# Reordering a two-batch attention and product-key FFN kernel: first-batch coefficients and up-projection moved, own-key pieces merged, last multiplies in halves

### What does this kernel compute?

```python
q = heads(concat([ctx, LN(x)]) @ Wq, 32); k, v = heads(LN(x) @ Wk, 8), heads(LN(x) @ Wv, 8)
ssm_k, ssm_v = heads(ctx @ Wsk, 8), heads(ctx @ Wsv, 8)
# causal windows: 64 keys back on the ssm part, 32 on the other; ALiBi slopes; D = 8
wei = softmax(where(mask, q @ [ssm_k, k].T / sqrt(8) + bias, -inf))
x = x + tanh(g_xattn) * (wei @ [ssm_v, v]) @ Wo
# product-key FFN on y = LN(x): 4 heads, 2 halves of 128 keys, top 8 of each, top 8 of the 64 sums
s1, i1 = top_k(y_q1 @ keys1.T, 8); s2, i2 = top_k(y_q2 @ keys2.T, 8)
score, pick = top_k(s1[:, None] + s2[None, :], 8)       # expert = i1 * 128 + i2, of E = 2048
hidden = silu(y @ e_down[expert]) * relu(score)
x = x + tanh(g_ffn) * hidden @ e_up[expert]
```

### What was edited?

- In TensorE's stream the coefficients of the first batch are made in two parts, one ahead of the transposition of the second batch's normalised rows, one behind its sub-key scores. They use PSUM banks 0 and 1 in turn. In VectorE's stream the multiplies follow them.
- The first up-projection comes in one piece ahead of the second batch's coefficients, with eight warming products behind it instead of ahead and five more between the halves of these coefficients. Two warming products in the second batch's attention go.
- The two pieces of the first block's own keys become one of 64 keys.
- The last two multiplies of the second batch are each done in halves, by experts, and so is its up-projection.
- The first batch's output projection comes ahead of the second batch's key projections, and the second batch's by some hidden groups earlier; VectorE's order follows.

```diff
--- before.py
+++ after.py
@@ -190,7 +190,7 @@
         att_ps = [banks[:, 2, :], banks[:, 6, :]]
         fq_ps = [[banks[:, 3, :], banks[:, 2, :]], [banks[:, 2, :], banks[:, 3, :]]]
         sims_ps = [[[banks[:, 3, :], banks[:, 6, :]], [banks[:, 2, :], banks[:, 7, :]]], [[banks[:, 2, :], banks[:, 6, :]], [banks[:, 3, :], banks[:, 7, :]]]]
-        coef_ps = [banks[:, 0, :], banks[:, 1, :], banks[:, 6, :], banks[:, 7, :]]
+        coef_ps = [[banks[:, i, :] for i in (0, 1, 0, 1)], [banks[:, i, :] for i in (0, 1, 6, 7)]]
         up_ps = [banks[:, 2, :], banks[:, 3, :]]
 
         x_loaded = per_batch(sem, "x_loaded")
@@ -444,11 +444,10 @@
             nc.scalar.activation(silu_table[:, :], half_neg[:, :], ACT.Silu)
             silus(0, (0,))
             o_t_copy(1)
-            silus(0, (1, 2))
+            silus(0, (1, 2, 3))
             xn2_copy(1)
             fq_copy(1)
             sims_copy(1)
-            silus(0, (3,))
             silus(1, range(4))
 
         @block.vector
@@ -625,23 +624,24 @@
                         att_normalise(1, 0)
                         att_normalise(1, 1)
                     dve.wait_ge(hot1_made, 2 * b + half + 1)
-                    if b == 0 and half == 1:
-                        att_residual(1)
-                        ffn_stats(1)
                     for part in range(3):
                         last = weighed(v, b, half, part)
                         if b == 0 and (half, part) == (1, 0):
+                            att_residual(1)
+                            ffn_stats(1)
+                        elif b == 0 and (half, part) == (1, 1):
                             ffn_norm(1)
                             v.tensor_tensor(hot2[b][:, qs], numbers(iota2, NK), paired(ib[:, 1, :], half, NK), ALU.is_equal)
                     last.then_inc(hots_ready, 1)
 
-            def activations(b):
+            def activations(b, cs, experts=range(NI1)):
 
                 dve.wait_ge(hs_ready, 4 * b + 4)
-                for c in range(4):
+                first, end = experts[0], experts[-1] + 1
+                for c in cs:
                     dve.wait_ge(coef_filled, 4 * b + c + 1)
-                    h = hs[b][:, :, :].rearrange("p a (j g) -> p a j g", j=4)[:, :, :, c * 8:c * 8 + 8]
-                    v.tensor_tensor(h, coef_ps[c].rearrange("p (g j a) -> p a j g", j=4, a=NI1), h, ALU.mult).then_inc(act_ready, 1)
+                    h = hs[b][:, first:end, :].rearrange("p a (j g) -> p a j g", j=4)[:, :, :, c * 8:c * 8 + 8]
+                    v.tensor_tensor(h, coef_ps[b][c].rearrange("p (g j a) -> p a j g", j=4, a=NI1)[:, first:end], h, ALU.mult).then_inc(act_ready, 1)
 
             def ffn_residual(b):
 
@@ -667,10 +667,10 @@
             maxima(0, 3)
             max_parts(0, 1)
             less_copy(0, 1)
-            q_spread(1, 0)
             dve.wait_ge(gates_ready, 1)
             att_normalise(0, 0)
             att_normalise(0, 1)
+            q_spread(1, 0)
             o_t_rest(0)
             q_spread(1, 1)
             att_residual(0)
@@ -688,14 +688,17 @@
             names = top_names(0, *ranks_of)
             top_places(0, *names)
             one_hots(0)
+            activations(0, (0, 1))
             best = top_halves(1)
             pairs = top_pairs(1, best)
+            activations(0, (2, 3))
             ranks_of = top_best(*pairs)
             names = top_names(1, *ranks_of)
-            activations(0)
             top_places(1, *names)
             one_hots(1)
-            activations(1)
+            activations(1, (0, 1))
+            activations(1, (2, 3), range(NI1 // 2))
+            activations(1, (2, 3), range(NI1 // 2, NI1))
             ffn_residual(0)
             ffn_residual(1)
 
@@ -836,7 +839,7 @@
 
                 if n:
                     return [(0, NEAR, n, near_at(n)[0], 0)]
-                return [(QB * i, QB, m, far_at(m)[0], NEAR) for i, m in enumerate(FAR)] + [(KB + QB * a, QB, 0, QB * a, KB + QB * a) for a in range(NSRC)]
+                return [(QB * i, QB, m, far_at(m)[0], NEAR) for i, m in enumerate(FAR)] + [(KB, KB, 0, 0, KB)]
 
             def near_free(b, p):
 
@@ -993,14 +996,14 @@
 
             def coefficients(b, cs=range(4)):
 
-                if b == 0:
-                    pe.wait_ge(sims_ready, 4 * B)
                 for c in cs:
                     if c % 2 == 0:
                         pe.wait_ge(hots_ready, 2 * b + c // 2 + 1)
-                    if b:
-                        pe.wait_ge(act_ready, c + 1)
-                    to = coef_ps[c].rearrange("p (g n) -> p g n", g=8)
+                    if b and c >= 2:
+                        pe.wait_ge(sims_ready, 4 * B)
+                    elif b or c >= 2:
+                        pe.wait_ge(act_ready, c + 3 if b else c - 1)
+                    to = coef_ps[b][c].rearrange("p (g n) -> p g n", g=8)
                     for gi in range(8):
                         gg = 8 * c + gi
                         for part in range(3):
@@ -1011,7 +1014,11 @@
             def up_project(b, groups=range(NI1)):
                 if b == 0 and 0 in groups:
                     pe.wait_ge(up_loaded, 16)
-                pe.wait_ge(act_ready, 4 * b + 4)
+                    pe.wait_ge(sims_ready, 4 * B)
+                if b == 0:
+                    pe.wait_ge(act_ready, 4)
+                else:
+                    pe.wait_ge(act_ready, 8 if groups[-1] < NI1 // 2 else 10)
                 for a in groups:
                     last = nc.tensor.matmul(up_ps[b][:, 0:HID], hs[b][:, a, :], up_sb[:, a, :], start=(a == 0), stop=(a == NI1 - 1))
                 if NI1 - 1 in groups:
@@ -1039,16 +1046,15 @@
             times_v(0, 0)
             times_v(0, 1)
             outputs(0, 0)
+            outputs(0, 1)
             project_q(1, (0,))
-            outputs(0, 1)
+            transpose_o(0)
             project_q(1, (1,))
+            project_o(0)
             project_k(1, 0)
-            transpose_o(0)
             project_k(1, 1)
-            project_o(0)
-            keep_warm(2, banks[:, 1, :])
+            transpose_xn2(0)
             max_both(1, 0)
-            transpose_xn2(0)
             max_alone(1, 2)
             query(0)
             sub_keys(0)
@@ -1068,29 +1074,28 @@
             hidden(0, 0, (0, 1))
             outputs(1, 1)
             hidden(0, 0, (2, 3))
-            hidden(0, 1)
             transpose_o(1)
-            hidden(0, 2, (0, 1))
+            hidden(0, 1, (0, 1, 2))
             project_o(1)
-            hidden(0, 2, (2, 3))
-            hidden(0, 3, (0, 1))
+            hidden(0, 1, (3,))
+            hidden(0, 2)
+            coefficients(0, (0, 1))
+            hidden(0, 3)
             transpose_xn2(1)
-            hidden(0, 3, (2, 3))
             query(1)
             sub_keys(1)
+            coefficients(0, (2, 3))
             hidden(1, 0)
             hidden(1, 1)
             hidden(1, 2)
-            coefficients(0)
             hidden(1, 3)
+            up_project(0)
             keep_warm(8, up_ps[1])
-
-            up_project(0, range(11))
             coefficients(1, (0, 1))
-            up_project(0, range(11, 14))
+            keep_warm(5, up_ps[1])
             coefficients(1, (2, 3))
-            up_project(0, range(14, NI1))
-            up_project(1)
+            up_project(1, range(NI1 // 2))
+            up_project(1, range(NI1 // 2, NI1))
 
 
 def constants():
```

### What does the profiler show before the change?

One profiled execution on the slowest core, in us unless ns is written; L12 is line 12 of the kernel. 1 busy time (PEld: TensorE's weight loads), 2 busy tenths in 40 slices (PEclk: granted clock), 3 DMA queues, 4 the chain that ended last, 5 costly groups with the idle time before them and its releaser, 6 DMA issues.

```text
span 100.0 us, 3009 instructions; the slowest of 8 cores (98.6 to 100.0 us)
## 1 busy us (share of the span) xinstructions
PE 91.7 (92%) x1314; PEld 74.4 (74%) x1314; DVE 62.6 (63%) x211; ACT 30.0 (30%) x66; POOL 6.2 (6%) x14
## 2 busy tenths in 40 slices
PE   6779999999899989999789999599999999999980
PEld 2149957766699568777369999599999688988860
DVE  0313829940036779699999726848999999951010
ACT  0510110579521211809594542126420200000000
POOL 7800010000000020000000000200000000000000
DMA  2989910000399799500000000000000000001001
GB/s 44 282 212 265 294 63 0 0 7 0 49 298 272 217 319 334 186 25 0 7 0 10 0 0 0 0 7 0 3 0 7 0 0 0 7 0 52 0 0 52
DMA packets 5037, 7.53 MB, mean 75 GB/s; under 512 B 480, under 2 KB 3904, under 8 KB 4768
## 3 DMA queue, kind: packets, MB, share of 16 engines
q1 hardware_dynamic: 4304, 6.55, 22.4%
q10 hardware_dynamic: 720, 0.79, 2.9%
HBM read 7.08 MB, written 0.26 MB: 73 GB/s over the span
## 4 chain that ended last, share of the span: by engine, by line
PE 59%; issue 28%; DVE 3%; DMA 3%; ACT 2%; POOL 1%; POOLq 1%
PE banks L708 21%; PE banks L1016 14%; PE banks L989 8%; PE banks L1007 6%; PE banks L761 3%; DMA x_in<-x 3%; ACT probs L373 2%; PE banks L955 2%; PE banks L971 1%; POOL rstd L330 1%; PE banks L770 1%; PE banks L919 1%; POOLq L83 1%; PE banks L936 1%; DVE stats L470 1%
## 5 line engine op out<-in xcount | busy, mean ns | idle before, releaser
L989 PE MATMUL banks<-xn_t,down_sb 128*128 128x128 f32 x128 | 15.6, 276 | 0.0
L989 PEld LDWEIGHTS banks<-xn_t,down_sb 128*128 128x128 f32 x128 | 14.9, 192 | 0.2
L1016 PE MATMUL banks<-up_sb,hs 128*128 128x256 f32 x64 | 14.6, 383 | 0.0
L1016 PEld LDWEIGHTS banks<-up_sb,hs 128*128 128x128 f32 x64 | 11.9, 190 | 1.8 <-DVE hs L644 0.2
L373 ACT ACTIVATE probs<-banks 128x512 f32<-128x512 f32 x16 | 8.4, 602 | 4.1 <-PE banks L708 4.0
L761 PE MATMUL banks<-const-bfloat16-1.0 128*128 128x512 bf16 x22 | 8.0, 517 | 0.8 <-PEq L1185 0.8
L409 ACT ACTIVATE hs<-banks 128x512 f32<-128x512 f32 x8 | 4.8, 603 | 9.6 <-PE banks L989 9.6
L708 PE MATMUL banks<-q_op,k_op 32*32 32x128 f32 (+1 forms) x224 | 7.1, 282 | 0.2 <-DVE m_neg L496 0.2
L487 DVE TENSOR_TENSOR q_op<-banks,small 128x512 f32<-128x512 f32 x4 | 2.7, 689 | 6.5 <-PE banks L708 6.4
L496 DVE TENSOR_REDUCE m_neg<-banks 128x4 f32<-128x640 f32 x8 | 6.5, 814 | 0.0
L708 PEld LDWEIGHTS banks<-k_op,q_op 32*128 32x128 f32 x128 | 5.1, 185 | 1.7 <-issue 1.7
(11 more groups left out here) (105 smaller groups left out, 148.9 us busy)
## 6 DMA issues: line engine op xcount, KB each, us to landing
down_sb<-down_t SPq DMA_DIRECT2D x1, 2048.0 KB, 10.4
up_sb<-up SPq DMA_DIRECT2D x1, 2048.0 KB, 17.9
fwq_sb<-fwq SPq DMA_DIRECT2D x1, 512.0 KB, 6.0
x_in<-x SPq DMA_DIRECT2D x2, 128.0 KB, 5.3
ctx_sb<-ctx_t ACTq DMA_DIRECT2D x2, 128.0 KB, 5.4
wq_sb<-wq ACTq DMA_DIRECT2D x1, 256.0 KB, 3.9
wq_sb<-wq SPq DMA_DIRECT2D x1, 256.0 KB, 7.3
wo_sb<-wo SPq DMA_DIRECT2D x1, 256.0 KB, 5.4
```

Source lines behind the costliest of these rows:

```text
L989: last = nc.tensor.matmul(banks[:, 4 + c % 2, i * T:(i + 1) * T], down_sb[:, k, a * NK:(a + 1) * NK], xn2_t[b][:, k, :], start=(k == 0), s ...
L1016: last = nc.tensor.matmul(up_ps[b][:, 0:HID], hs[b][:, a, :], up_sb[:, a, :], start=(a == 0), stop=(a == NI1 - 1))
```

### What were the times without the change?

| what | value |
|---|---|
| times of three runs | 102.0, 104.02, 175.78 us (median 104.02) |
| the profiled execution: time, span of its slowest core | 101.76 us, 100.0 us (cores 98.6 to 100.0) |
| TensorE matmul busy | 91.7 us, 92% |
| VectorE, ScalarE busy | 62.6 us, 30.0 us |
| granted TensorE clock, all cores | 1.0 |
| SiLU of 128x512 on ScalarE (L409), mean of 8 | 603 ns |
| multiply of 128x512 on VectorE (L644), mean of 8 | 684 ns |
| `keep_warm` product (L761), 22 of them | 8.0 us together |

### Did it help?

New time over old: 1.071, so slower.

The kernel after took 109.74 us (median of 10 runs, 108.51 to 111.51), the kernel before 102.89 us (median of 10; nine of them 101.73 to 104.02, one 175.78). The ratio is 1.071, 95% interval 1.065 to 1.078: slower by 7%. Ratios, and the counts of cores further down, leave out slow executions, in which one die ran over 1% longer than the other at a lower clock or the time was over 1.5% above the fastest of the same kernel. The profiled execution took 109.24 us.

A forecast was written before the change was run, and what follows sets the result against it. TensorE was taken to bound the tail: the last up-projection starts 1.2 to 1.3 us later, less 0.5 us upstream, net 0.7 us longer. From 101.8 to 102.0 us this gave 102.5 us, between 101.1 and 104.0 us.

The forecast's parts named there:

- merged pieces take 8 of 56 small products out of a 1.40 us stretch: Score windows, upstream of the tail: fewer small own-key products, and likewise elsewhere, save time; no separate size given.
- 0.5 us back: Upstream of the tail: merged pieces and two dropped warming products, against later own-key projections, together save 0.5 us.
- The time before: Starting point of the forecast: the undisturbed kernel before takes 101.8 to 102.0 us.
- Early coefficients and the late transposition: Second batch: 1.45 us of coefficients and 0.89 us of hidden groups fill TensorE's 1.18 us stop; transposition about 1.2 us later.
- ScalarE's copy: Behind the second batch's transposition: TensorE waits for a SiLU (0.60 us) and the copy (0.37 us), some 0.7 us.
- Five more warming products: Tail, between the halves of the second batch's coefficients: five eighths of 1.75 us, adding 1.1 us.
- The wait for the last half multiply: Tail, ahead of the last up-projection: TensorE waits about 0.65 us for VectorE's last half multiply.
- The tail as a whole: Start of the last up-projection: the stop removed, the waits and the warming products added make it 1.2 to 1.3 us later.
- The earlier output projection and the two warming products fewer: Upstream: dropped warming products counted in the 0.5 us saved; strongest opposite case: earlier projection and merged pieces save 2.5 us, 100.8 us.
- The predicted 0.7 us more: Whole kernel: net lengthening of 0.7 us, giving 102.5 us; chance of staying within 2% 0.82.

### Why was the prediction wrong?

The main cause of the measured 7% is the merge of the first block's own-key pieces from two of 32 keys into one of 64. Done alone, in the kernel before, it made the kernel slower by 5.0% (4.1 to 6.0%); with it undone and all else of the change kept, the kernel was 1.0% (0.2 to 1.8%) slower than the one before.

- **The step that failed: "merged pieces take 8 of 56 small products out of a 1.40 us stretch", worth part of 0.5 us back.** The stretch with 48 records took 2.38 us. I had counted records and taken their share of the time, 8/56 of 1.40 us or 0.2 us. But small products of one form overlap: in the kernel before, the weights of all 32 products of 32 columns were loaded within 0.20 us, so that taking out 8 of them saves next to nothing. The merged piece has 64 columns and its neighbours 32, and each change between the two cost 0.33 us. Reordering the same 48 records so that one such change was left instead of three gave 1.71 us. Mask and maxima products showed the same on a smaller scale, 0.96 to 1.28 us with 16 records instead of 20. On a core with full clock the merge costs 4.16 us; I had its sign wrong. The Trainium skill, "TensorEngine Tiling (Array Packing)", Tiling Modes, states that changing the tiling mode, and not just the tile, drains TensorE. The traces agree: each change to or from the 64-column form has a gap of 0.17 to 0.20 us before the next weight load, and the change from 128 to 32 columns, in both kernels, one of a little over 0.11 us.
- **The step that was missing: the clock, and when the cores start.** The forecast has no term for the clock; the profile before showed 1.0 on every core. After, 27 of 72 cores' records lay below 0.99 (10 of 56 before, 16 of 24 with the merge alone). In the profiled execution three cores lost it in the second batch's attention, and such a fall cost one core 0.95 us. But the slowest core of that execution had full clock from its first score window on. Its clock had fallen at 11 to 14 us, ahead of the merged pieces, and it reached that window at 17.79 us (the same core before: 15.83 us). The path from that window on explains 5.6 us on a core with full clock; the measured 7.1% is 7.3 us. How the other 1.7 us divide into falls in the attention, earlier falls and the scatter of the starts is open.
- **The time before was taken too low.** The forecast started from 101.8 to 102.0 us; the median of ten was 102.89 us. This alone does not bring 102.5 us near 109.74 us.
- **Early coefficients and the late transposition: right.** The stop of 1.18 us went away and a wait of 0.73 us for ScalarE's copy came (0.7 us was forecast). From the first hidden product to the transposition TensorE needs 10.61 us instead of 9.62 us, 1.0 us later where 1.2 us were forecast.
- **Five more warming products: right.** They took 1.09 us (1.1 us forecast), and without them the tail was 1.08 us shorter in the trace.
- **The wait for the last half multiply: close.** 0.52 us of idle TensorE for a forecast of 0.65 us. The tail as a whole grew by 1.10 us on the full-clock cores, where 1.2 to 1.3 us were forecast.
- **The earlier output projection and the two warming products fewer: no gain.** With the pieces split again, the path from the first score window to the first query product of the FFN was 22.52 us instead of 22.16 us, 0.36 us longer. In the same leg TensorE's wait for VectorE's normalised rows, ahead of their transposition, was 0.74 us where it had been 0.35 us. The part of the "0.5 us back" that was to come from here had the wrong sign too; which of the moves in this leg did it was not separated.

The predicted 0.7 us more is near what the change without the merge gave: with the pieces split it took 104.09 us beside a kernel before at 103.05 us on that chip, 1.0 us more, and the path of a core from its first score window on was 1.45 us longer.

### What carries over to other kernels?

Don't price small TensorE products by their number. Where they overlap in a packed array, the order of their forms sets the time: list the forms in a stretch one after the other, and count each change between them (0.33 us each here between 32 and 64 columns; from 128 to 32 columns was not priced by itself) before a merge that saves a few of them. If a merged form is needed, take all products of one form together; here that gave back 2 us without leaving out a product. A rise in TensorE's busy time with fewer instructions and the same mean duration is the sign to look for.

### What was unexpected of the hardware?

- A timeline row can hide a change of form: the row of 56 loads in 1.13 us in the kernel before contains a stop of a little over 0.11 us, where the weights go from 128 to 32 columns. Going from 32 to 64 columns and back shows as a row of its own each time (0.17 to 0.20 us without a load). A run of 4 records of 64 columns or of 8 of 32 columns between two changes took about the same 0.36 us.
- Cores that run one program in the same execution lost the clock or kept it: four of eight cores were at 0.964 to 0.984 and three at 1.000 in the profiled execution after.
